# Expert weights held stationary in a sorted mixture of experts, with the up results turned

## The chip, the core and the metric

The program runs on one core of a Trainium2 chip. The core has a matrix engine (TensorE, PE in the profile), VectorE (DVE), ScalarE (ACT), GpSimd (POOL) and SyncE (SP), which here only issues transfers. Each has its own queue of instructions and they wait for one another by semaphores. SBUF is the on-chip memory, PSUM the small memory into which TensorE writes. The metric is the device time of one execution in microseconds (us); lower is better.

## The reference

The input is x of 4 sequences with 1024 tokens of 128 numbers, all in float32. Three blocks follow each other: half a feed-forward block, attention over a window of 64 tokens with learned pair weights, and the same half feed-forward block again.

```python
x = x + 0.5 * ffn(layernorm(x))
x = x + attention(layernorm(x))      # gelu of 64 pair differences per token and head
x = x + 0.5 * ffn(layernorm(x))

def ffn(x):                          # E = 8 experts, D = 128, F = 512
    xn = x * rsqrt(mean(x * x) + 1e-6) * rms_w
    scores = softmax(xn @ gate_w.T)
    e = argmax(scores)               # one expert for each token
    h = silu(xn @ W1[e] + b1[e])     # up: 128 -> 512
    return (h @ W2[e] + b2[e]) * max(scores)   # down: 512 -> 128
```

## The kernel before

The 4096 tokens are 32 tiles of 128. For the feed-forward block each token is sent to a place sorted by its expert, with an indirect transfer (L513), so that a tile of the sorted list holds tokens of one expert. Padding makes 40 tiles in the first pass (phase 0) and 48 in the second (phase 1): there the first three sequences are 32 tiles and the last one, which is routed later, 16 more.

Both passes go over the sorted tiles in slots. In slot c, `expert` on TensorE does the up product of tile c + 1, turns the tokens of tile c + 2, turns silu's result of tile c and does the down product of tile c - 1. The tile's tokens (128 columns) are the stationary operand of the up product and W1[e] (512 columns) streams through it, so that the result has tokens on the partitions and the 512 hidden numbers along the row (L1136). VectorE adds the bias b1, a row that was copied to all 128 partitions (tile YT, named B1S; L862), ScalarE applies silu (L576). The down product needs hidden numbers on the partitions, so TensorE turns the 128x512 block in four pieces (L1150), ScalarE copies the turned block from PSUM to SBUF (L580, tiles HST), and four products follow, with the turned pieces stationary and W2[e] streaming (L1157). VectorE adds b2 (L869) and GpSimd sends each row back to its token's place (L522). L857 is VectorE's copy of the turned tokens out of PSUM, scaled by rms_w.

In the second pass other work is put between the slots by a table of slot numbers (L47 to L50): the last strips of attention (`numerators`, `cproj`) in slots 6 to 12 on TensorE, after slot 13 the norm of the last sequence on VectorE, in slots 16 to 24 its routing, after the store of tile 26 its scatter on GpSimd, after slot 43 the sums of the first three sequences on VectorE. Tile 32 is the first that needs that scatter.

Attention writes its weights into a band layout in memory and reads them back in strips (`bands`, L435 and L448). All these transfers are issued by SyncE in order; the ones of the last unit stand ahead of the loads of the second pass's sorted tiles (L383):

```python
            load_biases(1)
            bands(UNITS - 1)

            sp.wait_ge(scattered, 16 * (TILES + EARLY))
            for n in range(SORTED[1]):
```

Of the kernel before, what the change touches and what calls it, by code (L numbers as in the profile page):

```python
# [5 lines left out]
def prog(nc, x, W_disp, W_val, rel_pos_emb, W_strain, W_pos, W_bond, W_dmg, b_dmg, W_dmg_out,  # L6
# [50 lines left out]
    with ctx:  # L57
# [52 lines left out]
        B1S = YT  # L110
# [13 lines left out]
        HST = [[AF[1][:, i * FF:(i + 1) * FF] for i in range(2)],  # L124
# [19 lines left out]
        COLS = sb("COLS", [P, E + 1])  # L144
# [27 lines left out]
        ROWS = AF[6][0:E + 1, T:T + D]  # L172
# [62 lines left out]
        h_turned = sem("h_turned")  # L235
        ht_ready = sem("ht_ready")
# [79 lines left out]
        def experts_of(engine, ph, i, c, held):  # L316

            for t in (c + 1, c - 1):
                if inside(ph, i, t) and t not in held:  # L320
                    held[t] = engine.value_load(EID[0:1, bass.ds(UNROLL * i + t, 1)], min_val=0, max_val=E - 1)  # L321
            return held.get(c + 1), held.get(c - 1)
# [7 lines left out]
        def _(sp):  # L330
            for b in range(B):
                sp.dma_start(X[:, b * TB:(b + 1) * TB, :],
                             x[b].rearrange("(n p) d -> p n d", p=P)).then_inc(x_loaded[b], 16)
                if b == 0:
                    sp.dma_start(ROWS[0:E, :], gate_w).then_inc(rows_loaded, 16)
                    sp.dma_start(ROWS[E:E + 1, :], rms_w.unsqueeze(0)).then_inc(rows_loaded, 16)

# [73 lines left out]
            def band_slot(v, n):  # L411

                return LTS_BW[n - 2] if v == UNITS - 1 and n >= 2 else BWF[n % 2]

# [11 lines left out]
            def bands(v):  # L426

                for op in ("w0", "w1", "w2", "w3", "r0", "w4", "w5", "r1", "w6", "w7", "r2", "r3"):
                    n = int(op[1])
                    if op[0] == "w":  # L430
                        sp.wait_ge(wt_ready, TB * v + n + 1)
                        for z in range(P // KEYS):
                            to = bass.AP(tensor=band_d.tensor, offset=(n * P + z * KEYS) * HH * BANDW,
                                         ap=[[HH * BANDW + 1, KEYS], [BANDW, HH], [1, HORIZON]])
# [637 lines left out]
        def _(pe):  # L1072
# [341 lines left out]
            for c in range(-2, SORTED[1] + 1):  # L1414
                if c == EARLY + E - 1:
                    pe.wait_ge(eid_ready, 3)
# [34 lines left out]
```

## Time and profile before

| | us |
|---|---|
| median of 3 executions | 1548.37 |
| lowest and highest | 1547.6, 1549.89 |
| the profiled execution's own time | 1545.71 |
| its span, first to last instruction | 1543.9 |
| TensorE busy in the span | 1078.8 (70%) |
| VectorE busy | 1107.0 (72%) |
| ScalarE busy | 1080.5 (70%) |
| GpSimd busy | 1058.8 (69%) |

The span has three parts: routing and the first pass until about 212 us, attention until about 1290 us, and the second routing with the second pass until the end. The sums over the span are shares of very different stages: GpSimd, ScalarE and VectorE have nearly all their busy time in attention, so for this change the two passes over the sorted tiles are to be read by themselves, with the chain of work that ended last, the timeline of one tile and the busy time in single stretches. The engine names with a q (DVEq, SPq) are the sequencers' own instructions, which are not counted as busy.

### The profile page before, as it was taken

The numbers are of one execution on the slowest core, as the hardware profiler recorded it, in microseconds if no ns is written. First come the engines' busy times: TensorE is split into PE (matmuls) and PEld (weight loads), VectorE is DVE, ScalarE is ACT, GpSimd is POOL, SyncE is SP. The second block draws the span as 40 slices with busy tenths as digits, with TensorE's granted clock in tenths as the row PEclk, the third lists the DMA queues.
The fourth block names the chain that finished last, engine by engine and source line by source line (L and its number), as shares of the span: only waits on it lengthen the run. The fifth ranks groups of instructions, "written<-read, shape, count | busy, mean of one in ns | idle before, by whom it ended". The sixth has DMA issues, their size and how long they took to land.

```text
span 1543.9 us, 23675 instructions
## 1 busy us (share of the span) xinstructions
PE 1078.8 (70%) x8994; PEld 538.0 (35%) x8995; DVE 1107.0 (72%) x1729; ACT 1080.5 (70%) x511; POOL 1058.8 (69%) x293
## 2 busy tenths in 40 slices
PE   5149943666768787877876886877787775168974
PEld 4126632111323323323322432332332344146653
DVE  7514457777897897987989789789798876325534
ACT  1014412999999989989999999998999961023431
POOL 0443312999899889979989989978998930612342
PEclk9999975999999889999999999989999996579987
DMA  9111151000353236037036134323604735941132
GB/s 317 36 46 51 50 204 57 1 0 0 108 75 93 73 67 136 1 110 140 26 110 110 56 110 74 92 72 68 136 1 116 159 116 172 140 98 32 42 96 87
DMA packets 131750, 134.24 MB, mean 87 GB/s; under 512 B 74553, under 2 KB 110786, under 8 KB 130370
## 3 DMA queue, kind: packets, MB, share of 16 engines
q1 hardware_dynamic: 126786, 122.83, 32.7%
q0 software_dynamic: 4864, 10.00, 2.2%
q8 instruction: 72, 1.18, 0.3%
q14 instruction: 28, 0.23, 0.1%
HBM read 76.36 MB, written 56.44 MB: 86 GB/s over the span
## 4 chain that ended last, share of the span: by engine, by line
POOL 42%; PE 19%; ACT 14%; issue 11%; DVE 10%; DMA 3%; SPq 1%; DVEq 0%; POOLq 0%; ACTq 0%
POOL A L539 39%; ACT A L601 6%; ACT A L607 6%; PE CT L1136 6%; PE ACC L1157 4%; POOL sorted_tokens L513 2%; PE ACC L1150 2%; DVE LT L745 1%; DMA band<-R 1%; DVE A L905 1%; DVE X L876 1%; PE ACC L1200 1%; DVE A L719 1%; PE MX L1251 1%; DVE RD L975 1%
## 5 line engine op out<-in xcount | busy, mean ns | idle before, releaser
L539 POOL TENSOR_TENSOR A<-DPAD 128x4092 f32<-128x4092 f32 (+5 forms) x96 | 691.9, 7228 | 71.1 <-PE ACC L1200 70.7
L1200 PE MATMUL ACC<-A,WSEL 128*32 128x512 f32 (+15 forms) x4032 | 505.2, 617 | 184.4 <-ACT A L601 154.8
L905 DVE SCALAR_TENSOR_TENSOR A<-SPAD,PCOL,CT 128x1022 f32<-128x1022 f32 (+15 forms) x504 | 596.9, 1246 | 47.6 <-PE ACC L1200 47.4
L601 ACT ACTIVATE A<-A,BDMG 128x3072 f32<-128x3072 f32 (+15 forms) x128 | 456.2, 3564 | 19.4 <-POOL A L539 18.8
L607 ACT ACTIVATE A<-A 128x3072 f32<-128x3072 f32 (+15 forms) x128 | 444.4, 3472 | 23.2 <-DVE A L905 23.2
L1200 PEld LDWEIGHTS ACC<-A,WSEL 128*32 128x32 f32 x4032 | 114.8, 112 | 461.4 <-issue 217.2
L539 POOL TENSOR_TENSOR A<-DPAD,DNOW 128x3072 f32<-128x3072 f32 (+3 forms) x32 | 218.4, 6825 | 58.9 <-DVE DPAD L889 50.2
L576 ACT ACTIVATE A<-A 128x512 f32<-128x512 f32 x88 | 55.4, 630 | 284.7 <-DVE A L862 284.7
L522 POOL DMA_INDIRECT expert_outputs<-A x88 | 85.3, 970 | 209.0 <-DVE A L869 203.3
L513 POOL DMA_INDIRECT sorted_tokens<-LT,A x64 | 62.3, 974 | 95.8 <-DVE A L828 76.9
L857 DVE TENSOR_SCALAR A<-ACC,COLS 128x128 f32<-128x128 f32 x48 | 16.8, 351 | 85.3 <-PE ACC L1143 80.7
L1136 PE MATMUL CT<-A 128*128 x96 | 57.7, 686 | 16.1 <-DVE A L857 15.8
L1270 PE MATMUL MX<-R,V 64*32 64x128 f32 (+1 forms) x2176 | 65.5, 262 | 2.8
L1251 PE MATMUL MX<-LT,SELROW 128*128 128x512 f32 x128 | 61.4, 625 | 4.1 <-DVE V L967 4.1
L1270 PEld LDWEIGHTS MX<-R,V 64*32 64x32 f32 x2176 | 52.5, 106 | 27.5 <-issue 17.6
L862 DVE TENSOR_TENSOR A<-CT,YT 128x512 f32<-128x512 f32 x88 | 60.0, 681 | 1.8 <-PE CT L1136 1.8
L857 DVE TENSOR_SCALAR A<-MX,COLS 128x128 f32<-128x128 f32 x40 | 14.0, 351 | 65.4 <-PE MX L1143 65.4
L975 DVE RECIPROCAL RD<-MX 128x512 f32<-128x512 f32 x16 | 53.5, 3347 | 7.3 <-PE MX L1251 7.2
L1150 PE MATMUL ACC<-IDENT,A 128*128 128x128 f32 x352 | 55.6, 283 | 1.4 <-ACT A L576 1.4
L914 DVE SCALAR_TENSOR_TENSOR LT<-LT,ACC 128x1024 f32<-128x1024 f32 x32 | 38.6, 1207 | 21.5 <-PE ACC L1200 20.5
L1150 PEld LDWEIGHTS ACC<-IDENT,A 128*128 128x128 f32 x352 | 43.3, 147 | 30.3 <-issue 24.8
L1157 PE MATMUL ACC<-A,SPAD 128*128 x384 | 52.9, 282 | 0.7 <-DVE A L869 0.7
(178 smaller groups left out, 1241.6 us busy)
## 6 DMA issues: line engine op xcount, KB each, us to landing
R<-band SPq DMA_DIRECT2D x32, 1024.0 KB, 7.7
exponentials<-LT SPq DMA_DIRECT2D x8, 2080.0 KB, 6.3
R<-exponentials SPq DMA_DIRECT2D x8, 2048.0 KB, 12.5
band<-R SPq DMA_DIRECT2D x128, 128.0 KB, 6.4
sorted_tokens<-R SPq DMA_DIRECT2D x2, 3096.0 KB, 13.4
A<-sorted_tokens SPq DMA_DIRECT2D x88, 64.5 KB, 1.9
YT<-in_L_ffn_b_dram SPq DMA_DIRECT2D x2, 2048.0 KB, 13.2
LT<-expert_outputs SPq DMA_DIRECT2D x8, 512.0 KB, 5.6
```

The lines of the kernel that those rows point to most:

```text
L513: pool.indirect_dma_start(out=xs_d, out_offset=bass.IndirectOffsetOnAxis(POS[:, n:n + 1], 0), in_=UID[:, n, :], in_offset=None).then_inc(s ...
L522: pool.indirect_dma_start(out=ys_d, out_offset=bass.IndirectOffsetOnAxis(XS[t % UNROLL][:, D:D + 1].bitcast(u32), 0), in_=YB[t % 4], in_of ...
L539: pool.tensor_tensor(DQ[m % 2][:, 0:n, lo:T], one, other, ALU.subtract).then_inc(diff_d, 1)
L601: act.activation(quad, quad, ACT.Gelu, bias=BDMG[:, :], scale=-1.0 if negated(m) else 1.0).then_inc(gelu_d, 1)
L607: act.activation(quad, quad, ACT.Gelu).then_inc(gelu_b, 1)
L905: last = dve.scalar_tensor_tensor(BQ[m % 2][:, i, lo:T], SPAD[:, PAD - back:PAD - back + T - lo], PCOL[:, HORIZON - 1 - j:HORIZON - j], SP ...
L1136: pe.matmul(CT[:, k * BANK:(k + 1) * BANK], XST[k], W1F[ph][:, bass.ds(e_up * FF, FF)], start=True, stop=True).then_inc(up_done, 1)
L1150: last = pe.transpose(ACC[0][:, at:at + P], HS_[ph][k][:, f * P:(f + 1) * P], IDENT[:, :])
L1157: last = pe.matmul(DOWN[ph][k], HST[ph][k][:, f * P:(f + 1) * P], W2F[ph][:, bass.ds(e_down * FF + f * D, D)], start=(f == 0), stop=(f == ...
L1200: last = pe.matmul(sums[32 * q:32 * q + 32, cols], WSEL[:, kind, k, :], src, start=(k == 0), stop=(k == 3), tile_position=(0, 32 * q), ski ...
L1251: last = pe.matmul(MX[half][:, :], SELROW[:, :], LT[hh][:, g, half * BANK:(half + 1) * BANK], start=(g == 0), stop=(g == GROUPS - 1))
L1270: return pe.matmul(MX[bank][32 * q:32 * q + 32, at:at + width], V[keys, blk, q, 16 * r:16 * r + 32], bands[keys, i, 4 * r + q, first:first ...
```

## The change

Before each up product ScalarE copies W1[e] of the tile (128x512) from the weights of all experts to one of two fixed places (W1C, which takes the room of HST). TensorE holds a quarter of it stationary and streams the turned tokens (128 columns) through it, four times. The result has hidden numbers on the partitions and tokens along the row, which is what the down product wants as its stationary operand. So the four turns, the copy L580 and a slot of the pipeline fall away: slot c is now up of tile c + 1, turning tokens of c + 2, down of c. The bias b1 becomes 32 columns of COLS, one for each expert and quarter, made by the first transpose from rows that a third small transfer loads; VectorE adds four columns, each over 128 tokens. The 2 MB broadcast of b1 is gone in both passes. VectorE's load of the expert number moves from the slot's start to between L857 and the bias, TensorE's to between the token turn and the down product, and ScalarE gets one ahead of its copy. `bands` of the last unit is issued by ScalarE ahead of its first slot of the second pass. The second pass turns its tokens into two PSUM places as the first does.

```diff
-        HST = [[AF[1][:, i * FF:(i + 1) * FF] for i in range(2)],
+        W1C = [[AF[1][:, i * FF:(i + 1) * FF] for i in range(2)],
                [SPAD[:, i * FF:(i + 1) * FF] for i in range(2)]]
...
-        COLS = sb("COLS", [P, E + 1])
+        COLS = sb("COLS", [P, E + 1 + E * FC])
+        B1C = COLS[:, E + 1:E + 1 + E * FC]
...
-        XT = [[MX[k][:, 0:P] for k in range(2)], [ACC[1][:, 0:P]] * 2]
-        DOWN = [[ACC[1][:, k * BANK:k * BANK + D] for k in range(2)], [ACC[1][:, BANK:BANK + D]] * 2]
-        DEPTH = (2, 1)
+        XT = [[MX[k][:, 0:P] for k in range(2)], [ACC[0][:, k * BANK:k * BANK + P] for k in range(2)]]
+        DOWN = [ACC[1][:, k * BANK:k * BANK + D] for k in range(2)]
...
+        def expert_of(engine, ph, i, t, held):
+            if t not in held:
+                held[t] = engine.value_load(EID[0:1, bass.ds(UNROLL * i + t, 1)], min_val=0, max_val=E - 1)
+            return held[t]
...
                     sp.dma_start(ROWS[E:E + 1, :], rms_w.unsqueeze(0)).then_inc(rows_loaded, 16)
+                    sp.dma_start(ROWS[E + 1:E + 1 + E * FC, :], b1.rearrange("e (c f) -> (e c) f", c=FC)
+                                 ).then_inc(rows_loaded, 16)
...
             def load_biases(ph):
-                sp.dma_start(B1S[:, :], b1.rearrange("e f -> (e f)").partition_broadcast(P)
-                             ).then_inc(ffn_loaded, 16)
...
             load_biases(1)
-            bands(UNITS - 1)
...
-            def silu(ph, i, c, held):
+            def expert(ph, i, c, held):
+                if inside(ph, i, c + 2):
+                    e = expert_of(act, ph, i, c + 2, held)
+                    later(up_done, act, ph, i, c + 2, 2)
+                    act.activation(W1C[ph][(c + 2) % 2], W1F[ph][:, bass.ds(e * FF, FF)], ACT.Copy).then_inc(w1_ready, 1)
                 if inside(ph, i, c + 1):
                     later(biased, act, ph, i, c + 1, 0)
-                    later(h_turned, act, ph, i, c + 1, 2)
+                    later(down_done, act, ph, i, c + 1, 2)
                     act.activation(HS_[ph][(c + 1) % 2], HB[(c + 1) % 2], ACT.Silu).then_inc(silu_done, 1)
-                if inside(ph, i, c):
-                    later(h_turned, act, ph, i, c, 0)
-                    later(down_done, act, ph, i, c, 2)
-                    act.activation(HST[ph][c % 2], ACC[0][:, (c % 2) * BANK:(c % 2 + 1) * BANK], ACT.Copy
-                                   ).then_inc(ht_ready, 1)
...
             gate_exponentials(1)
+            bands(act, UNITS - 1)
...
-                    dve.tensor_tensor(HB[k], CT[:, k * BANK:(k + 1) * BANK], B1S[:, bass.ds(e_up * FF, FF)],
+                    dve.tensor_tensor(HB[k].rearrange("p (f t) -> p f t", t=P),
+                                      CT[:, k * BANK:(k + 1) * BANK].rearrange("p (f t) -> p f t", t=P),
+                                      B1C[:, bass.ds(e * FC, FC)].unsqueeze(2).broadcast_to([P, FC, P]),
                                       ALU.add).then_inc(biased, 1)
...
-                    pe.matmul(CT[:, k * BANK:(k + 1) * BANK], XST[k], W1F[ph][:, bass.ds(e_up * FF, FF)],
-                              start=True, stop=True).then_inc(up_done, 1)
+                    for f in range(FC):
+                        last = pe.matmul(CT[:, k * BANK + f * P:k * BANK + (f + 1) * P], W1C[ph][k][:, f * P:(f + 1) * P],
+                                         XST[k], start=True, stop=True)
+                    last.then_inc(up_done, 1)
...
-                    for f in range(FC):
-                        at = k * BANK + f * P
-                        last = pe.transpose(ACC[0][:, at:at + P], HS_[ph][k][:, f * P:(f + 1) * P], IDENT[:, :])
-                    last.then_inc(h_turned, 1)
...
-                        last = pe.matmul(DOWN[ph][k], HST[ph][k][:, f * P:(f + 1) * P],
-                                         W2F[ph][:, bass.ds(e_down * FF + f * D, D)],
+                        last = pe.matmul(DOWN[k], HS_[ph][k][:, f * P:(f + 1) * P],
+                                         W2F[ph][:, bass.ds(e * FF + f * D, D)],
```

The first place is a slot in the middle of the first pass on TensorE, before. ISA is register work of the sequencer, CT the up result, MX the turned tokens, ACC of L1150 the turned hidden block and ACC of L1157 the down result.

```order
L321 TENSOR_LOAD A
L321 ISA x2
L1136 ISA [waits biased,xt_ready]
L1136 MATMUL CT<-R,A 128x512
L1143 MATMUL MX<-IDENT,A 128x128 [waits xt_ready,x_arrived5]
L1150 MATMUL ACC<-IDENT,A 128x128 [waits ht_ready,silu_done]
L1150 MATMUL ACC<-IDENT,A 128x128 x3
L1157 ISA [waits y_ready,ht_ready]
L1157 MATMUL ACC<-R,A 128x128
L1157 ISA
L1157 MATMUL ACC<-R,A 128x128
L1157 ISA
```

And the same slot in the changed program, where L1144 is the up product, L1152 the token turn and L1159 the down product.

```order
L1144 MATMUL CT<-A 128x128 [waits biased,w1_ready,xt_ready]
L1144 MATMUL CT<-A 128x128 x3
L1152 MATMUL MX<-IDENT,A 128x128 [waits xt_ready,x_arrived5]
L319 TENSOR_LOAD A
L319 ISA x2
L1159 ISA [waits y_ready,silu_done]
L1159 MATMUL ACC<-R,A 128x128
L1159 ISA
L1159 MATMUL ACC<-R,A 128x128
L1159 ISA
```

One product of 512 columns became four of 128, the four turns are gone, and the load of the expert number stands between the token turn and the down product, ahead of the wait for silu.

The second place is the same slot on VectorE, before: the down result's sum, the load, the turned tokens' copy, the bias.

```order
L321 TENSOR_LOAD A
L321 ISA x2
L857 TENSOR_SCALAR A<-MX,COLS 128x128 [waits up_done,x_turned]
L862 ISA [waits silu_done,up_done]
L862 TENSOR_TENSOR A<-CT,YT 128x512
L869 ISA [waits down_done]
L869 TENSOR_TENSOR A<-ACC,RD 128x128
```

In the changed program the slot begins with the tokens' copy (L861); L867 is the bias and L877 the down result's sum.

```order
L861 TENSOR_SCALAR A<-MX,COLS 128x128 [waits up_done,x_turned]
L319 TENSOR_LOAD A
L319 ISA x2
L867 ISA [waits silu_done,up_done]
L867 TENSOR_TENSOR A<-CT,COLS 128x512
L877 ISA [waits down_done]
L877 TENSOR_TENSOR A<-ACC,RD 128x128
```

The load stood ahead of the token copy and stands now behind it and ahead of the bias.

The third place is the end of the last unit's band transfers, on SyncE before, where the sorted tiles' loads come next.

```order
L435 DMA band<-R 64x8x64 [waits wt_ready]
L435 DMA band<-R 64x8x64
L448 DMA R<-band 128x2x1024 [waits lts_turned,band_written1,band_written0]
L448 DMA R<-band 128x2x1024 [waits lts_turned,band_written3,band_written2]
L383 DMA A<-sorted_tokens 128x129 [waits scattered]
L383 DMA A<-sorted_tokens 128x129 x7
```

In the changed program they stand on ScalarE, ahead of its first load of an expert number in the second pass, and L573 is the copy of W1.

```order
L335 DMA band<-R 64x8x64 [waits wt_ready]
L335 DMA band<-R 64x8x64
L335 DMA band<-R 64x8x64 [waits wt_ready]
L335 DMA band<-R 64x8x64
L348 DMA R<-band 128x2x1024 [waits lts_turned,band_written1,band_written0]
L348 DMA R<-band 128x2x1024 [waits lts_turned,band_written3,band_written2]
L319 TENSOR_LOAD A [waits ffn_loaded,eid_ready]
L319 ISA x2
L573 ISA [waits up_done]
L573 ACTIVATE SPAD<-A 128x512
```

SyncE's loads of the sorted tiles no longer stand behind the bands; ScalarE's first weight copy and first silu of the second pass do.

## Rows read from the trace of the kernel before

**Rows 1.** Chain that ended last, steady tiles: start us, us, what

```profile
1485.06 1.00 PE CT L1136 x2
1486.18 0.44 PE ACC L1150 x4
1486.61 0.89 PE ACC L1157 x8
...
1508.92 1.01 PE CT L1136 x2
```

**Rows 2.** Stretches: busy us of PE, PEld, DVE, ACT, POOL; granted clock; DMA

```profile
1430.00:1462.00 32.00, 28.36 (x168) 20.21 (x169) 18.54 (x67) 14.27 (x24) 9.68 (x10) 1.00 0.14 40
1477.00:1511.00 34.00, 34.00 (x207) 26.12 (x206) 17.08 (x41) 14.50 (x26) 12.62 (x13) 0.94 0.35 96
```

**Rows 3.** Chain that ended last, first pass over the tiles

```profile
119.21 0.93 PE CT L1136 x2
...
183.81 0.89 PE CT L1136 x2
...
208.00 2.24 DMA expert_outputs<-A
```

**Rows 4.** Timeline of one tile: start us, us, engine, line, operation

```profile
1488.29 0.27 PE L1143 MATMUL ACC<-IDENT,A 128*128 128x128 f32 x1
1488.61 0.35 DVE L857 TENSOR_SCALAR A<-ACC,COLS 128x128 f32<-128x128 f32 x1 [0.66 <-PE ACC L1143]
1488.84 1.06 PE L1157 MATMUL ACC<-A,SPAD 128*128 x8
1488.87 0.68 DVE L862 TENSOR_TENSOR A<-CT,YT 128x512 f32<-128x512 f32 x1
1489.59 0.63 ACT L576 ACTIVATE A<-A 128x512 f32<-128x512 f32 x1 [1.25 <-DVE A L862]
1490.04 0.29 DVE L869 TENSOR_TENSOR A<-ACC,DPAD 128x128 f32<-128x128 f32 x1 [0.49 <-PE ACC L1157]
```

**Rows 5.** Chain that ended last, second pass

```profile
1357.48 0.37 SPq L448
1357.90 4.64 DMA A<-sorted_tokens
...
1363.83 2.07 PE CT L1136 x2
...
1412.86 1.66 DVE A L719 x8
...
1462.08 0.97 POOL expert_outputs L522
...
1476.63 0.47 PE ACC L1143
...
1511.98 1.93 DVE X L876 x7
...
1519.29 0.36 DVE A L857
...
1531.75 2.25 DMA expert_outputs<-A
```

**Rows 6.** Line 321, the loads of expert numbers: ns min/median/max, first and last start

```profile
L321 DVEq TENSOR_LOAD <-A x96: 299/304/940, 97.6 to 1524.8; - x96
```

**Rows 7.** Lines 299 and 321 on VectorE's sequencer, 1487.5 to 1488.7 us

```profile
L299 DVEq EVENT_SEMAPHORE  x2: 21/21/21, 1488.3 to 1488.6; - x2
L321 DVEq TENSOR_LOAD <-A x1: 303/303/303, 1487.7 to 1487.7; - x1
```

**Rows 8.** Line 580, the copies that fall away

```profile
L580 ACT ACTIVATE SPAD<-ACC x48: 578/579/597, 1370.5 to 1528.2; 128x512 f32<-128x512 f32 x48
```

**Rows 9.** Chain that ended last, start of the program

```profile
1.82 3.20 DMA A<-in_L_ffn_rms_w_dram
```

**Rows 10.** Line 435, the band writes issued by SyncE

```profile
L435 SPq DMA_DIRECT2D band<-R x128: 574/642/5113, 442.3 to 1348.3; - x128
```

More of the change, by code:

```diff
@@ L314, in inside, with band_slot, bands @@
             return not isinstance(i, int) or 0 <= UNROLL * i + c < SORTED[ph]
[L316 to L322, printed above, removed]
+        def expert_of(engine, ph, i, t, held):
+            if t not in held:
+                held[t] = engine.value_load(EID[0:1, bass.ds(UNROLL * i + t, 1)], min_val=0, max_val=E - 1)
+            return held[t]
+        def band_slot(v, n):
+            return LTS_BW[n - 2] if v == UNITS - 1 and n >= 2 else BWF[n % 2]
+        def bands(queue, v):
+            for op in ("w0", "w1", "w2", "w3", "r0", "w4", "w5", "r1", "w6", "w7", "r2", "r3"):
+                n = int(op[1])
+                if op[0] == "w":
+                    queue.wait_ge(wt_ready, TB * v + n + 1)
+                    for z in range(P // KEYS):
+                        to = bass.AP(tensor=band_d.tensor, offset=(n * P + z * KEYS) * HH * BANDW,
+                                     ap=[[HH * BANDW + 1, KEYS], [BANDW, HH], [1, HORIZON]])
+                        queue.dma_start(to, WT[n % 4][z * KEYS:(z + 1) * KEYS, :, :]
+                                     ).then_inc(band_written[n % 4], 16)
+                else:
+                    for blk in (2 * n, 2 * n + 1):
+                        queue.wait_ge(band_written[blk % 4], 32 * (2 * v + blk // 4 + 1))
+                    if v == UNITS - 1 and n >= 2:
+                        queue.wait_ge(lts_turned, TB * UNITS)
+                    elif 4 * v + n - 1 > 0:
+                        queue.wait_ge(num_done, 4 * v + n - 1)
+                    if v == 0 and n == 0:
+                        queue.wait_ge(xs_cleared, 32)
+                    queue.dma_start(band_slot(v, n), band_d[2 * n:2 * n + 2].rearrange("i s c -> s i c")
+                                 ).then_inc(bw_loaded[n % 2], 16)
         block = ctx.enter_context(nc.Block())
@@ L456, in _ @@
                 skew(v, v % 2)
-                bands(v)
+                bands(sp, v)
             sp.wait_ge(d_used, QUADS * UNITS)
@@ L584, in _ @@
             gate_exponentials(0)
-            slots(act, lambda i, c, held: silu(0, i, c, held))
+            act.wait_ge(eid_ready, 1)
+            act.wait_ge(weights_ready, 6)
+            act.wait_ge(ffn_loaded, 16 * (E + 2))
+            slots(act, lambda i, c, held: expert(0, i, c, held))
             act.wait_ge(consts_ready, 1)
@@ L640, in _ @@
             gate_exponentials(1)
+            bands(act, UNITS - 1)
+            act.wait_ge(eid_ready, 2)
+            act.wait_ge(ffn_loaded, 2 * 16 * (E + 2))
+            held = {}
             for c in range(-2, SORTED[1] + 1):
-                silu(1, 0, c, None)
+                if c == EARLY + E - 2:
+                    act.wait_ge(eid_ready, 3)
+                expert(1, 0, c, held)
                 if c == TURN:
@@ L1039, in _ @@
                 task(m, 0, UNITS - 1, B - 1)
-            dve.wait_ge(ffn_loaded, 2 * 16 * (E + 3))
+            dve.wait_ge(ffn_loaded, 2 * 16 * (E + 2))
             held = {}
```

70 lines of the change are left out of this document (21 added, 49 removed).

## The prediction, made before the changed kernel ran

> **What bounds the kernel now.** I first read the chain that ended last, in each pass over the sorted tiles. In the steady part of the second pass it stays on TensorE: up product 1.00 us, turns of the hidden block 0.44, down product 0.89, and the up product again [rows 1]; ten tiles from 1485.06 to 1508.92 us make 2.386 us a tile. The busy time of the stretch agrees: TensorE 34.00 of 34.00 us, VectorE and ScalarE half of it, at a granted clock of 0.94 [rows 2]. The first pass is slower: its 24 looped tiles take from 119.21 to 183.81 us, 2.69 a tile [rows 3]. So what TensorE does in a slot is worth time here, and attention, between the passes, is not touched. Then I read one tile across the engines [rows 4], because with TensorE's share cut the steps from engine to engine may come to decide, and then the pass's ends and breaks [rows 3, 5].
>
> **TensorE's own work.** Off: four turns, 0.44 us a tile [rows 1]. The up product changes from 512 streamed columns in one piece to 128 columns in four pieces with a weight load each. That is exactly the form of the down product, 0.89 us [rows 1]; the old one is 0.86 at best. So TensorE goes from 2.30 to 0.89 + 0.11 (token turn, a quarter of 0.44) + 0.89 = 1.89 us a tile. If this were all, 88 tiles at 0.44 would save 39 us.
>
> The Trainium skill, "Perfetto Trace Analysis", section "Matmuls", says that larger matmuls are more efficient than smaller ones, which speaks against the four pieces. The down product's row puts the loss at 0.03 us a tile; were the rule strong enough to double that time, TensorE would need 2.78 us a tile and the change would lose.
>
> **The steps from engine to engine.** The same rows give the path of a tile after the change. From the start of its up product: 0.89 until the next tile's token turn starts; 0.32 from that (1488.29) to VectorE's token copy (1488.61); from there to the bias, before, 0.26 (1488.87); 0.72 from bias to silu (1489.59); 0.63 for silu and about 0.24 for the wait, the address and the first weight load until the down product's first matmul [rows 4]. New in it is VectorE's load of the expert number, now between token copy and bias. The load is 0.30 us on the sequencer [rows 6], and with the arithmetic and assertion behind it the block lasts from 1487.7 to 1488.3, about 0.63 [rows 7]. Does it run while the token copy waits? The last semaphore wait in that stretch stands at 1488.6 [rows 7]. It is for the silu of the tile before, which by the period was done at 1489.59 + 0.63 - 2.39 = 1487.83, and it starts only as the token copy starts (1488.61): VectorE's sequencer stands at the copy's wait. So the load begins with the copy, and the bias comes 0.82 after the copy instead of 0.26. Sum: 0.89 + 0.32 + 0.82 + 0.72 + 0.87 = 3.62 us from a tile's up product to its down product. The up product of tile c + 1 follows the down product of c - 1 by 0.89. So two slots cannot take less than 3.62 + 0.89 = 4.51: **2.26 us a tile**, above TensorE's 1.89. Against 2.386 this saves 0.13 and not 0.44; TensorE will idle before the down product, waiting for silu.
>
> ScalarE: the copy from PSUM that goes is 0.58 [rows 8], the weight copy that comes reads SBUF as silu does, 0.58 to 0.63. Its load of the expert number starts with silu of tile c (ScalarE waits like VectorE), so copy c + 2 is ready 0.63 + 0.17 + 0.63 = 1.43 us after silu's start, and the up product could start at 1.7. The down product of c occupies TensorE until 0.87 + 0.89 = 1.76. It is hidden, with 0.06 us to spare. No row shows a load on ScalarE; I bound it by 0.30 and 0.94, the middle and the longest of VectorE's [rows 6], and take the first. The bias with four broadcast columns has the same 512 elements; 0.68 [rows 4].
>
> In the loop the waits cost register work: 2.69 - 2.39 = 0.30 us a tile more than in the second pass. It stays, so 2.56.
>
> **First pass.** Start of the program: one more small load in front of the first transpose, which waited 3.20 us for the row load before it [rows 9]: between 0 and 1, I take +0.5. Tiles 0 to 8 start at half clock, where TensorE needs 2 x 1.89 = 3.8 us a tile, so little is won: -0.5. Loop: 24 x (2.69 - 2.56) = -3.1. From 183.81 to the last store at 208.00 are 24.2 us [rows 3]; after: 0.6 for the loop's end, 7 x 2.26, and from up product to store 3.62 - 1.2 (no next tile to wait for) + 1.2 (down product to VectorE's sum, 1488.84 to 1490.04 [rows 4]) + 0.6 = 4.6 with an uncertain 0.4, together 21.0: -3.2. Sum **-6.3 us**. The 2 MB broadcasts of b1 end nothing in the chain: 0.
>
> **Start of the second pass.** Now SyncE issues the last band read at 1357.48, then the tiles' loads; the first lands 4.64 us later and the first up product starts at 1363.83 [rows 5]. After: the tiles' loads no longer wait for this, but ScalarE does, since the weight copy and silu stand behind the same transfers. Its issues can take what SyncE's take, 0.57 to 5.11 us each [rows 10]. What waits behind them on ScalarE is all of the pass. I assume that they end at the same time: 1357.85 + 0.63 load + 0.17 + 0.63 copy + 0.3 = 1359.6, **-4.2**. The cover that is gone: if the tiles' loads compete with the last band writes, it is up to 4 less.
>
> The Trainium skill, "DMA: Bandwidth & Descriptors", section "Issuing engines are not separate DMA queues", says that transfers of different issuing engines share the same DMA engines and only issue time is saved. By it the band transfers land no earlier, and the gain is only SyncE's issue order, as above.
>
> **Through the second pass.** The first four tiles run at half clock (the up product at 1363.83 takes 2.07 [rows 5]), 3.8 us of TensorE a tile: +0.9. Eight steady tiles: -1.0. After each of three inserts of attention work the path has caught up and one slot is TensorE's 1.89: -1.1. The norm at 1412.86 stands now behind the sum of tile 13, not 12: +2.3, while that sum comes a slot and a copy earlier (2.39 + 0.44 + 0.58 = 3.4): -1.1 together. The norm starts 6.5 us earlier, and one more tile is then done, 2.3. Twelve tiles with routing on VectorE, -1.0. So the store of tile 26, 1462.08, comes **9.8 us earlier**. The scatter is behind it and tile 32 behind the scatter, 14.55 us later as before (1476.63) [rows 5]; TensorE idles longer there, and the gain of tiles 27 to 31 is lost. From the turn of tile 32 to the sums at 1511.98: 35.3 now. After: tile 32 at half clock, 1.8 (down product of tile 30) + 1.8 + 0.2 + 0.3 + 0.8 + 0.7 + 0.9 + 1.8 + 0.2 = 8.5, then 11 x 2.26 and 0.3: 33.7, -1.6. From the sums to the last store, 19.8 with five tiles. After, with four: 7.3 to the next token copy (1519.29), 8.7 for tiles 46 and 47, which begin at half clock, and 0.6: 16.6, -3.2 [rows 5]. Sum for the pass **-14.6**.
>
> Total: -6.3 - 14.6 = -20.9, that is 1523.0 of span, 1524.8 for the profiled execution (1.8 lies around the span). The median is 2.66 above that execution: **1527.5 us**.
>
> **The rivals.**
> 1. *The load runs ahead.* VectorE's number is loaded while the token copy waits, so the bias comes 0.26 after it. Then two slots take 3.06 + 0.89 = 3.95, 1.98 a tile. Of the 88 tiles about 60 are neither hidden by the scatter nor at half clock: 60 x 0.28 = 17 less, 1511. Against it stands the wait at 1488.6 [rows 7]. The Trainium skill, "Advanced Engine Details and Errata", section "Sequencer Loop", has an engine's instruction pushed into a queue where it waits while control work goes on, which would give this time. Chance 0.1.
> 2. *Small costs add.* 0.1 to 0.15 us more in each step that has only 0.06 to spare, on ScalarE or TensorE's sequencer, or bands that hold ScalarE 4 us longer: the steady tile stays near 2.39 and the breaks alone pay, 1536 (1532 to 1545). Chance 0.25.
> 3. *ScalarE becomes the bound, slower than before.* Its load, weight copy and silu form a ring of their own with the up product. If its load with address work takes 1.8 us instead of 0.8, the up product waits 1.0 in each second step, 0.5 a tile: 88 x 0.5 = 44 on top, less hidden parts, 1558. It turns slower where the load block passes about 1.35 us. The longest load of VectorE, 0.94 [rows 6], speaks for it, its middle, 0.30, against. Chance 0.08.
> 4. *Half clock.* TensorE is now busy 1.89 of 2.26, 84%. If the clock fell, a tile would take 3.8, and over 1560 would come of it. But from 1430 to 1462 us it was busy 28.36 of 32.00 and the clock stayed 1.00 [rows 2]. Chance 0.03.
>
> **How the numbers follow.** Forecast 0.54, with its own range from 1519 to 1535; rivals 0.1, 0.25, 0.08 and 0.03. About 0.2% (3 us) is what a measurement of this kernel can tell from no change: faster means under 1545.3. The upper end of rival 2 gives 0.04 to the same. So faster 0.85, same 0.05, slower 0.10. The range takes in most of rival 1 and of rival 2: 1512 to 1543.
>
> **What would show it.** Right: turns and L580 gone; four up matmuls 0.89 us; in the second pass 2.2 to 2.3 us a tile with TensorE idle about 0.35 before the down product and the chain passing over VectorE and ScalarE; a bias that starts 0.8 after the token copy; first up product near 1359.6; the sum of tile 26 about 10 us earlier, the scatter's gap as long as before or longer. Wrong: a bias 0.26 after the copy (rival 1), TensorE waiting for the weight copy (rival 3), or ScalarE's last band issue well after 1358.

## The result, and the profile after

| | before | changed | ratio, 95% interval |
|---|---|---|---|
| first comparison, median us (range) | 1547.98 (1545.44 to 1549.89) | 1525.59 (1521.35 to 1528.18) | 0.9854 [0.9823, 0.9885] |
| the same program again, other executions | 1545.18 (1541.49 to 1546.18) | 1520.50 (1518.58 to 1521.48) | 0.9839 [0.9822, 0.9855] |

The kernel became 22.4 us faster (1547.98 - 1525.59); the forecast was 20.9, a median of 1527.5. The ratios leave out one execution that ran at a much lower granted clock (the kernel "first and unrolled" of chip C, 1846.46 us at 0.616, against 0.91 in its others). The profiled execution took 1528.18 us with a span of 1526.3. First the page: busy time by engine, and the groups of the new expert slots (busy us, mean ns | idle before, releaser).

```profile
PE 1045.0 (68%) x9170; PEld 551.0 (36%) x9171; DVE 1109.8 (73%) x1729; ACT 1092.7 (72%) x512; POOL 1059.0 (69%) x293
...
L577 ACT ACTIVATE A<-A 128x512 f32<-128x512 f32 x88 | 55.4, 630 | 154.5 <-DVE A L867 152.3
...
L867 DVE TENSOR_TENSOR A<-CT,COLS 128x512 f32<-128x512 f32 x88 | 60.9, 692 | 45.6 <-issue 32.8
```

L867 is the bias, L577 silu, and in what follows L861 the token copy. Silu's idle time ends on the bias, and the bias's own idle time ends on "issue", not on TensorE: something on VectorE's sequencer is in the way. The chain that ended last shows it, in the steady tiles of the second pass (start us, us, what).

```profile
1471.78 1.15 PE ACC L1159 x8
1472.93 0.89 PE CT L1144 x8
1473.82 0.12 PE ACC L1152
...
1473.97 0.31 DVE A L861
...
1474.32 0.19 DVEq L319
...
1474.80 0.70 DVE A L867
...
1475.53 0.64 ACT A L577
...
1476.29 1.15 PE ACC L1159 x8
```

In [rows 1] the chain never left TensorE. Now it goes once around the engines in every two tiles: down product, up product, turn, token copy, expert number (L319), bias, silu, down product. From 1471.78 to 1476.29 us are 4.51 us for two tiles, 2.26 a tile. The timeline of the same stretch has the starts of single instructions, and what ended the idle time of TensorE.

```profile
1471.78 1.15 PE L1159 MATMUL ACC<-A 128*128 x8 [0.48 <-ACT A L577]
...
1472.77 1.06 PE L1144 MATMUL CT<-A,SPAD 128*128 128x128 f32 x8
...
1473.66 0.27 PE L1152 MATMUL ACC<-IDENT,A 128*128 128x128 f32 x1
...
1473.97 0.35 DVE L861 TENSOR_SCALAR A<-ACC,COLS 128x128 f32<-128x128 f32 x1 [0.60 <-PE ACC L1152]
...
1474.80 0.69 DVE L867 TENSOR_TENSOR A<-CT,COLS 128x512 f32<-128x512 f32 x1 [0.48 <-issue]
```

Copy to bias is 0.83 us, where [rows 4] had 0.26, and TensorE waits 0.48 us for silu before a down product. The load between them, seen on VectorE's sequencer from 1473.8 to 1474.9 us:

```profile
L319 DVEq TENSOR_LOAD <-A x1: 302/302/302, 1474.0 to 1474.0; - x1
```

It starts with the token copy (1473.97) and not before it: it did not run ahead while the copy waited. The busy times of three stretches (first pass, start and end of the second; columns as in [rows 2]):

```profile
124.00:197.00 73.00, 64.86 (x521) 59.09 (x520) 39.20 (x92) 37.78 (x60) 30.06 (x31) 1.00 0.18 52
1370.00:1400.00 30.00, 27.87 (x436) 24.98 (x435) 13.21 (x31) 11.34 (x18) 8.72 (x9) 1.00 0.16 44
1466.00:1498.00 32.00, 29.20 (x236) 27.81 (x236) 17.35 (x40) 16.38 (x26) 12.62 (x13) 0.95 0.37 103
```

TensorE is no longer busy all the time (29.20 of 32.00, before 34.00 of 34.00), and the granted clock stays at 1.00 (2.4 GHz) in the first two and at 0.95 in the third, where [rows 2] had 0.94. The chain at the two passes' ends and breaks, the counterpart of [rows 3, 5]:

```profile
119.90 0.89 PE CT L1144 x8
...
197.20 2.24 DMA expert_outputs<-A
...
1341.90 13.64 DMA band<-R
...
1357.46 2.05 PE CT L1144 x8
...
1450.40 0.97 POOL expert_outputs L519
...
1464.83 0.47 PE ACC L1152
...
1514.18 2.24 DMA expert_outputs<-A
```

Set against the same events of before, the time went here. The column "again" is the second profile of the same program; its events (and before's first copy and tile 32) are the starts of the same instructions.

| piece | forecast | measured | again |
|---|---|---|---|
| start of the program to the first token copy | +0.5 | +0.5 | +0.2 |
| tiles 0 to 8 | -0.5 | +0.2 | +0.2 |
| 24 looped tiles | -3.1 | -7.6 | -7.6 |
| end of the first pass | -3.2 | -3.5 | -3.5 |
| attention between the passes (untouched) | 0 | +1.7 | +1.7 |
| routing to the second pass's first up product | -4.2 | +2.4 | -3.9 |
| from there to the sum of tile 26 | -5.6 | -5.3 | -5.7 |
| scatter and restart | 0 | -0.1 | 0 |
| tile 32 to the end | -4.8 | -5.9 | -6.1 |
| sum (spans 1543.9, 1526.3, 1519.2) | -20.9 | -17.6 | -24.7 |

The sum of the forecast lies between the two profiles, which differ from each other by 7.1 us, 6.3 of it in one row: the start of the second pass. That row, the loop's row and the part of the expert number are what the experiments are about.

### The profile page after: what moved, and what is told of

Its sections match the earlier page's. It is cut to its first block, busy times and chain, and to the rows that moved or that the text cites. A ratio compares the mean times of both kernels' runs of the same rounds, so it can differ in the third digit from the quotient of the medians.

```text
span 1526.3 us, 24106 instructions
## 1 busy us (share of the span) xinstructions
PE 1045.0 (68%) x9170; PEld 551.0 (36%) x9171; DVE 1109.8 (73%) x1729; ACT 1092.7 (72%) x512; POOL 1059.0 (69%) x293
## 4 chain that ended last, share of the span: by engine, by line
POOL 43%; ACT 14%; PE 13%; DVE 12%; issue 11%; DMA 3%; DVEq 1%; ACTq 1%; POOLq 0%; SPq 0%
POOL A L536 40%; ACT A L600 6%; ACT A L606 5%; PE ACC L1159 3%; PE CT L1144 3%; POOL sorted_tokens L510 2%; DMA band<-R 2%; DVE A L867 2%; ACT A L577 1%; PE ACC L1202 1%; DVE LT L750 1%; DVE A L912 1%; DVE X L883 1%; DVE A L724 1%; PE MX L1253 1%
## 5 line engine op out<-in xcount | busy, mean ns | idle before, releaser
L1202 PE MATMUL ACC<-A,WSEL 128*32 128x512 f32 (+15 forms) x4032 | 505.1, 617 | 188.6 <-ACT A L600 158.8
L600 ACT ACTIVATE A<-A,BDMG 128x3072 f32<-128x3072 f32 (+15 forms) x128 | 456.2, 3564 | 20.0 <-POOL A L536 19.2
L1202 PEld LDWEIGHTS ACC<-A,WSEL 128*32 128x32 f32 x4032 | 114.1, 112 | 465.4 <-issue 216.3
L577 ACT ACTIVATE A<-A 128x512 f32<-128x512 f32 x88 | 55.4, 630 | 154.5 <-DVE A L867 152.3
L867 DVE TENSOR_TENSOR A<-CT,COLS 128x512 f32<-128x512 f32 x88 | 60.9, 692 | 45.6 <-issue 32.8
L573 ACT ACTIVATE SPAD<-A 128x512 f32 x48 | 30.2, 629 | 64.9 <-issue 63.1
L861 DVE TENSOR_SCALAR A<-ACC,COLS 128x128 f32<-128x128 f32 x48 | 16.8, 350 | 70.0 <-PE ACC L1152 69.8
L1144 PE MATMUL CT<-A,SPAD 128*128 128x128 f32 x384 | 57.4, 297 | 14.6 <-DVE A L861 12.6
L1159 PE MATMUL ACC<-A 128*128 x384 | 56.9, 294 | 11.5 <-ACT A L577 10.8
L1272 PEld LDWEIGHTS MX<-R,V 64*32 64x32 f32 x2176 | 52.5, 106 | 27.5 <-issue 17.6
L1144 PEld LDWEIGHTS CT<-A,SPAD 128*128 128x128 f32 x384 | 52.0, 210 | 16.7 <-DVE A L861 15.3
L1159 PEld LDWEIGHTS ACC<-A 128*128 128x128 f32 x384 | 49.7, 202 | 18.3 <-issue 18.0
L921 DVE SCALAR_TENSOR_TENSOR LT<-LT,ACC 128x1024 f32<-128x1024 f32 x32 | 38.6, 1206 | 21.7 <-PE ACC L1202 20.8
```

The lines of the kernel that those rows point to most:

```text
L600: act.activation(quad, quad, ACT.Gelu, bias=BDMG[:, :], scale=-1.0 if negated(m) else 1.0).then_inc(gelu_d, 1)
L867: dve.tensor_tensor(HB[k].rearrange("p (f t) -> p f t", t=P), CT[:, k * BANK:(k + 1) * BANK].rearrange("p (f t) -> p f t", t=P), B1C[:, ba ...
L1144: last = pe.matmul(CT[:, k * BANK + f * P:k * BANK + (f + 1) * P], W1C[ph][k][:, f * P:(f + 1) * P], XST[k], start=True, stop=True)
L1159: last = pe.matmul(DOWN[k], HS_[ph][k][:, f * P:(f + 1) * P], W2F[ph][:, bass.ds(e * FF + f * D, D)], start=(f == 0), stop=(f == FC - 1))
L1202: last = pe.matmul(sums[32 * q:32 * q + 32, cols], WSEL[:, kind, k, :], src, start=(k == 0), stop=(k == 3), tile_position=(0, 32 * q), ski ...
L1272: return pe.matmul(MX[bank][32 * q:32 * q + 32, at:at + width], V[keys, blk, q, 16 * r:16 * r + 32], bands[keys, i, 4 * r + q, first:first ...
```

## The experiments

Each kernel is the changed one with the edit shown, unless said otherwise. "Loop" is the mean tile from tile 8 to 32 of the first pass, "start" the time from the end of the second pass's routing to its first up product, "attention" the time from the first pass's last sum to the end of that routing; all are read from the traces as differences of starts.

| run | median us | ratio to before | loop | start | attention | span |
|---|---|---|---|---|---|---|
| before | 1547.98 | 1 | 2.692 | 50.9 | 1105.9 | 1543.9 |
| change | 1525.59 | 0.9854 | 2.373 | 53.3 | 1107.5 | 1526.3 |
| A: change again | 1520.50 | 0.9839 | 2.374 | 47.0 | 1107.5 | 1519.2 |
| A: number loaded first | 1500.91 | 0.972 [0.9703, 0.9736] | 2.065 | 47.1 | 1106.2 | 1497.8 |
| A: bands back on SyncE | 1523.05 | 0.9848 [0.982, 0.9877] | 2.373 | 51.7 | 1104.0 | 1522.3 |
| A: tiles on ScalarE | 1514.42 | 0.9808 [0.9792, 0.9825] | 2.373 | 46.3 | 1101.0 | 1511.4 |
| B: small copy | 1521.77, one run | | 2.373 | 51.7 | 1106.1 | 1519.9 |
| B: before, unrolled | 1541.04, one run | | 2.401 | 53.6 | 1105.9 | 1539.2 |
| B: change, unrolled | 1521.17, one run | | 2.270 | 51.7 | 1107.5 | 1519.3 |
| B: all moves | 1505.60 | 0.9718 [0.9694, 0.9742] | 2.069 | 50.3 | 1109.4 | 1505.3 |
| C: number first, again | 1500.20 | 0.9692 [0.967, 0.9715] | 2.065 | 47.4 | 1106.7 | 1499.4 |
| C: number behind bias | 1497.07 | 0.9693 [0.967, 0.9716] | 2.136 | 47.2 | 1101.8 | 1493.7 |
| C: first and unrolled | 1496.63 | 0.9683 [0.966, 0.9707] | 1.985 | 48.1 | 1101.7 | 1492.4 |

A, B and C are three chips; before had a median of 1545.18 on A, 1549.00 on B and 1547.24 on C. So only runs of one letter are compared by their times.

**The change again.** No edit. It was the base for its three neighbours and told how far two profiles of one program agree.

> The changed kernel as it is, beside the variants of this call. My theory of its steady tile (token copy, load of the expert number, bias, silu, down product: 3.62 us, and 0.89 behind it, in two slots) gives 2.26 us a tile in the second pass, as in its first profile. The rivals give the same here; it is the base of the next three. About 1526 us, 0.985 of the kernel before.

Measured: 1520.50 us. The loop (2.374), the second pass's tile (2.262) and the attention (1107.5) repeat to 0.1 us; the start does not (47.0 against 53.3).

**The number loaded at the head of the slot.** VectorE then waits anyway, for the token turn.

```diff
             def expert(ph, i, c, held):
+                if inside(ph, i, c + 1):
+                    expert_of(dve, ph, i, c + 1, held)
                 if inside(ph, i, c + 2):
```

> Only VectorE's load of the expert number moves, from between token copy and bias to the slot's start, where the kernel before has it. My theory: the load stood on the path with its whole block, so the bias starts 0.26 us behind the token copy instead of 0.83, two slots take 3.06 + 0.89 us, and a steady tile of the second pass takes 1.98 us instead of 2.26. About 60 of 88 tiles gain 0.28: 17 us less than the changed kernel. Rival (the path is set by ScalarE's load and weight copy, or by TensorE's sequencer): the bias starts earlier and the tile stays at 2.2 us or above, at most 4 us less.

Its timeline in the second pass:

```profile
1451.81 0.35 DVE L863 TENSOR_SCALAR A<-ACC,COLS 128x128 f32<-128x128 f32 x1 [0.60 <-PE ACC L1154]
...
1452.08 0.68 DVE L869 TENSOR_TENSOR A<-CT,COLS 128x512 f32<-128x512 f32 x1
```

The bias (L869 here) starts 0.27 us after the copy, and the median falls by 19.6 us against the change on the same chip. The up products of the steady part follow each other by 2.05 and 1.90 us in turn, 1.98 a tile, as expected; one longer slot (2.41 us here, 3.07 in the second profile of this kernel, where TensorE waits for a sorted tile's load of 6.87 us) raises the mean over the stretch to 2.02 and 2.08. So the load was on the path, at full length, once in two tiles. Of the span's 21.4 us the first pass gives 13.5 (7.4 in the loop, 3.9 in tiles 0 to 8), the second 6.6, the attention 1.3.

Not all of the 3.9 us in tiles 0 to 8 are the load's. In the change the up product of tile 2 still takes 1.71 us, about twice the later 0.89. In the kernel "tiles on ScalarE" below, whose first pass has the same code as the change, the same product takes 0.89 already:

```profile
105.45 1.71 PE CT L1144 x8
```

```profile
104.40 0.89 PE CT L1147 x8
```

There tiles 0 to 8 take 19.9 us, against 21.7 in the change and 17.8 with the number first. So up to 1.8 of the 3.9 come from when TensorE's products become short, and that differed between programs with equal code at this place. The granted clock is 1.00 from 96 to 120 us in both kernels and does not show this change of pace. This is also the test of rival 1 turned round: had the sequencer run ahead of the waiting token copy, this edit would have changed nothing.

The Trainium skill, "Advanced Engine Details and Errata", section "Sequencer Loop", has an engine instruction pushed into a queue, where it waits for its semaphore, and control instructions executed by the sequencer itself. Read as a promise that the load runs ahead of a waiting copy, it is not what VectorE did here: 0.83 us with the load between, 0.27 without, and the measurement decides.

**The bands back on SyncE.** This undoes the queue part of the change alone.

```diff
             load_biases(1)
+            bands(sp, UNITS - 1)
...
             gate_exponentials(1)
-            bands(act, UNITS - 1)
```

> The last unit's band transfers stand on SyncE again, ahead of the tiles' loads; all else is the changed kernel. Theory: on ScalarE the bands took 44.4 us from first to last issue against 37.5 before, because the tiles' loads ran beside them on the same DMA engines; back on SyncE they take about 37.5 again, the first tile lands 4 to 5 us later and the first up product of the second pass comes 2 us earlier than in the changed kernel: 2 us less, in the time hard to see, in the profile clear. Rival (the move hides the tiles' landing, as I predicted): 4 us more.

Chain at the start of the second pass, the change on chip A first, then this kernel:

```profile
1336.78 12.20 DMA band<-R
...
1350.90 2.05 PE CT L1144 x8
```

```profile
1335.92 9.24 DMA band<-R
...
1345.64 5.16 DMA A<-sorted_tokens
...
1352.00 2.08 PE CT L1144 x8
```

With the bands on SyncE the start takes 51.7 us instead of 47.0: the move is worth 4.7 us on this chip, near the prediction's term (4.2). What I expected of this run, 2 us less, was wrong; its rival, 4 more, came. The view of transfers shows what the first profile had in its place. Issue to landing, median us, between 1290 and 1360 us; the change's first profile, then this kernel:

```profile
band<-R ACTq DMA_DIRECT2D x16, 128.0 KB, 13.2
A<-sorted_tokens SPq DMA_DIRECT2D x8, 64.5 KB, 10.5
```

```profile
band<-R SPq DMA_DIRECT2D x16, 128.0 KB, 10.6
A<-sorted_tokens SPq DMA_DIRECT2D x8, 64.5 KB, 4.6
```

Where the tiles' loads stand behind the bands on one queue (before, this kernel, and before unrolled) the last band write before the last read takes 9.12, 9.24 and 10.06 us. In the eight runs with the bands on ScalarE and the tiles' loads beside them it takes 12.20 to 13.64. That the tiles' loads cause the 3 us is not shown. In the next kernel they run beside the bands too, only with the queues exchanged, and there the last band write takes 10.13 us (11.42 in "all moves"):

```profile
band<-R SPq DMA_DIRECT2D x16, 128.0 KB, 11.0
A<-sorted_tokens ACTq DMA_DIRECT2D x8, 64.5 KB, 6.8
```

And the whole sequence, from the first band issue to the last read, does not grow by them on chip A: 37.5 to 37.8 us in all four kernels, with either order. On chip B it was 42.4 us for the change unrolled, 41.6 for "all moves" and 39.6 for before unrolled, on chip C 37.9 to 38.8, and in the first profiles 44.0 for the change and 37.2 for before. The Trainium skill, "DMA: Bandwidth & Descriptors", section "Issuing engines are not separate DMA queues", says that transfers issued by different engines share the same DMA engines; the tiles' landing, 6.6 us (chip A) and 10.5 us (first profile) beside the bands against 4.6 behind them, agrees. The net of the move was therefore -4.7 us (A), -1.9 (B: 53.6 to 51.7) and +2.4 in the first pair. The time difference of the two kernels (1523.05 against 1520.50, overlapping ranges) is smaller than the 4.7, since the attention was 3.5 us shorter in the one with the bands on SyncE.

**Also the first tiles' loads on ScalarE**, as it waits there in any case; the bands stay on SyncE as in the last edit.

```diff
             sp.wait_ge(scattered, 16 * (TILES + EARLY))
-            for n in range(SORTED[1]):
+            for n in range(UNROLL, SORTED[1]):
...
-            bands(act, UNITS - 1)
+            act.wait_ge(scattered, 16 * (TILES + EARLY))
+            for n in range(UNROLL):
+                act.dma_start(XS[n], xs_d[n * P:(n + 1) * P, :]).then_inc(x_arrived[n], 16)
```

> The band transfers on SyncE as in the kernel before, and the first eight tiles' loads of the second pass on ScalarE, as soon as the tokens are scattered, so that neither engine's queue puts the bands ahead of the expert work. Theory: what held the start was that ScalarE stood behind the last band read; now the first up product waits for the scatter and a tile's landing alone, at about 1352 instead of 1357.5 us, so 5 us less than the changed kernel. Rival (the DMA engines are full until the bands are done, whoever issues): the tiles land no earlier than 1355 and the gain is under 2 us.

The start is 46.3 us, 0.7 less than with the change's own order: which of the two queues has which transfers hardly matters, that they are two does. The 5 us that I expected were reckoned from the first profile's 53.3. The median is 6.1 us lower all the same, and 6.5 us of span come from the attention and 1.8 from tiles 0 to 8 of the first pass, whose code is the same in both. This is not a gain of the edit; more on it below.

**A small weight copy.** ScalarE copies 8 columns instead of 512, so the up product uses weights of an earlier tile for the rest.

```diff
-                    act.activation(W1C[ph][(c + 2) % 2], W1F[ph][:, bass.ds(e * FF, FF)], ACT.Copy).then_inc(w1_ready, 1)
+                    w = FF if isinstance(i, int) and UNROLL * i + c + 2 < 2 else 8
+                    act.activation(W1C[ph][(c + 2) % 2][:, 0:w], W1F[ph][:, bass.ds(e * FF, w)], ACT.Copy).then_inc(w1_ready, 1)
```

> ScalarE copies 8 columns of W1 instead of 512 for every tile but the first two, so the up products of the other tiles use stale weights: the copy costs about 0.2 us instead of 0.63, all waits stay. My theory: the weight copy has 0.06 us to spare in the steady tile and is hidden, so the second pass stays at 2.26 us a tile and the first at 2.37. Rival (ScalarE's ring of load, weight copy and silu sets the slot): 0.2 us a tile less, 2.05, and about 15 us less in all.

The copy (L574 here) takes 208 ns in the view by tile, and the chain keeps its period:

```profile
L574 ACT ACTIVATE SPAD<-A x10: 208/208/210, 1469.9 to 1489.8; 128x8 f32 x10
```

```profile
1469.97 1.15 PE ACC L1160 x8
...
1474.50 1.15 PE ACC L1160 x8
```

4.53 us for two tiles, as with the full copy; the loop stays at 2.373. The full copy of 0.63 us is hidden. Rival 3 has no ground in the copy; its other part, ScalarE's load, is moved in "all moves" below.

**Both kernels without the hardware loop.** The first pass is written out in each.

```diff
-            for i in (0, None, LOOPS):
...
+            held = {}
+            for c in range(-2, SORTED[0] + 1):
+                slot(0, c, held)
```

> The kernel before with the first pass's hardware loop written out on TensorE, VectorE and ScalarE. Theory A: the 0.30 us a tile that its looped tiles cost over the second pass is register work of the waits on TensorE's sequencer and the double loads at each round's start; written out they fall away, 2.39 to 2.40 us a tile, 7 us less. Theory B: it belongs to the first pass's data movement (stores and loads of tiles), and stays: 2.69.

> The changed kernel with the same loop written out. Theory A: here TensorE's sequencer works while the array waits for silu, so of the loop's 0.30 us only a part lies on the path; 2.37 us a tile fall to the second pass's 2.26, 2.6 us less in all, against 7 in the kernel before. Theory B (the loop's cost is the same for any body): it was 0.30 in both and the looped tile falls by 0.30 to 2.07.

The chain of the first pass, before unrolled, then the change unrolled:

```profile
130.83 0.86 PE CT L1130 x2
...
133.13 1.01 PE CT L1130 x2
```

```profile
130.65 1.15 PE ACC L1153 x8
131.80 0.89 PE CT L1138 x8
...
132.92 1.15 PE ACC L1153 x8
```

The loop costs before 2.692 - 2.401 = 0.29 us a tile, and the changed kernel only 2.373 - 2.270 = 0.10. The chains say where. Before, the chain from 119.21 to 183.81 us has 5.5 us of "issue" ahead of TensorE's up products; unrolled, the same tiles have 0.02. In the changed kernel's loop the number's load has come onto the chain, on VectorE. Before, then the change:

```profile
145.70 0.93 issue
```

```profile
139.81 0.31 DVEq L319
```

I read it so: in before the loop's register work stood between the instructions of TensorE, the bound; now each engine of the ring idles between its turns and does most of it then, which no run tests by itself. My "it stays" was wrong: it added to a bound a cost that belongs to one engine, after that engine had ceased to be the bound. The 0.19 us between the two costs, 24 times, are 4.6 us: the miss of the loop's row (7.6 against 3.1).

**All moves together:** the number first, the bands on SyncE and tiles on ScalarE, and ScalarE's own number loaded one slot earlier, behind its weight copy.

```diff
+                if inside(ph, i, c + 3) and c < (UNROLL if ph == 0 else SORTED[1]):
+                    expert_of(act, ph, i, c + 3, held)
                 if inside(ph, i, c + 1):
                     later(biased, act, ph, i, c + 1, 0)
```

> Together: VectorE's load of the expert number at the slot's start, ScalarE's behind the weight copy and one tile ahead, the band transfers on SyncE and the first eight tiles' loads of the second pass on ScalarE. Theory: with the bias early the steady tile was 2.03 us, of which 1.89 is TensorE's own and the path asks for 1.98; ScalarE's load is hidden already and taking it away gives nothing. So 2.03 us a tile again and 1500 us or 1 to 2 less. Rival (ScalarE is the last 0.1): 1.90 to 1.95 us a tile and 1494.

A ratio of 0.9718, no better than the number first alone (0.972 on A, 0.9692 on C). The loop is 2.069 against 2.065: ScalarE's load was hidden already, which leaves rival 3 no ground there either. The 1505.60 us are 5.6 above what I expected; the start (50.3) and the attention (1109.4) are each 3.2 us longer than with the number first on chip A.

**The number first, again, and two variants on chip C:** the load behind the bias, one tile ahead, and the load first in the unrolled form.

> The variant with VectorE's load at the slot's start once more, as the base for the next two on the same chip: 2.06 us a looped tile, 2.03 or a little less a steady tile of the second pass, 0.972 of the kernel before. The rivals give the same.

```diff
                                       ALU.add).then_inc(biased, 1)
+                if inside(ph, i, c + 2) and c < (UNROLL if ph == 0 else SORTED[1]):
+                    expert_of(dve, ph, i, c + 2, held)
```

> VectorE's load stands right behind the bias, one tile ahead, and not at the slot's start. If the load at the slot's start is fully covered by the wait for the token turn (theory), both give the same tile, 2.03 us, and the same time. Rival (at this pace the load again delays the token copy, as VectorE's queue has only 0.1 us to spare): behind the bias it is free, 1.95 us a tile, 4 us less.

> Load first, and the first pass's loop written out. By what writing out gave the changed kernel (0.10 us a tile) the looped tiles fall from 2.06 to about 1.96 us, 2.4 us less in all, the best of all variants: about 0.970 of the kernel before. Rival (TensorE's 1.89 us and its sequencer hold it already): 2.06 stays.

The gain of the load's place repeats (0.9692). Behind the bias it is as good in the median but not in the loop (2.136, where I had expected no difference); its 5.7 us of span less than the first variant's are mostly attention (4.9). Unrolled, the first pass's chain lies on TensorE alone:

```profile
122.17 0.89 PE CT L1140 x8
...
124.23 0.89 PE CT L1140 x8
126.13 0.89 PE CT L1140 x8
```

1.98 us a tile, the 1.98 of rival 1, 0.09 above TensorE's own 1.89. It is slower than the 1.96 that I expected. The loop's part is 24 x 0.08 = 1.9 us; the rest of what separates it from "number first, again" is attention (5.0). The intervals overlap, so I do not call it faster than that one. It beats before by 3.2% and the change as well.

**What stays open: the attention.** Its code is untouched in all these kernels, and it took 1101.0 to 1109.4 us: nearly the same in two profiles of one program (1107.5 twice; number first, 1106.2 and 1106.7), different between programs. The chain of the change on chip A, then TensorE's timeline, then the chain of "tiles on ScalarE", at the same place of the work:

```profile
523.22 6.39 issue
```

```profile
525.91 3.63 PE L1202 MATMUL ACC<-A,WSEL 128*32 128x509 f32 x16 [5.11 <-ACT A L600]
```

```profile
518.69 4.68 issue
```

A hole of 6.39 us against one of 4.68. The chain has five such holes, each about 6.4 or 4.68 us long: four long and one short in the change, three and two in "tiles on ScalarE". They are holes of GpSimd, which waits there for TensorE's L1202, and this for ScalarE's L600. The sums of GpSimd's wait between 210 and 1280 us (us, times, longest), the change and then "tiles on ScalarE":

```profile
POOL A L536 <- PE ACC L1202: 81.2, 41, 6.4
POOL A L537 <- PE ACC L1205: 74.6, 42, 6.4
```

This wait is 74.6 to 83.4 us in the thirteen traces, and the attention without it is 1025.8 to 1026.6 us in every one. So all of the difference lies in it. Why ScalarE comes later for TensorE in one program than in another, whether by the code's place in memory or by the phase of the engines to each other, no run here tells. I made no kernel that moves only the code; it stays open, and it sets a floor of several us under any claim on a small edit of this kernel.

## Why the prediction was right, and where it was not

**Right, and shown.** Turns and PSUM copy are gone. The four pieces of the up product take 0.89 us, the down product's row, against 0.86 for the old form, so the rule of the Trainium skill that larger matmuls are more efficient ("Perfetto Trace Analysis", "Matmuls") was worth 0.03 us here, as taken. The bias came 0.83 us after the copy (forecast 0.82), the steady tile took 2.26 (forecast 2.26), TensorE waits 0.48 us before a down product (forecast about 0.35), the weight copy is hidden, the clock did not fall. Moving the load, and nothing else, gives 19.6 us, where rival 1 had 17 as its price. The extra is mostly in tiles 0 to 8 (3.9 us, up to 1.8 of them not the load's) and in the attention (1.3). I had held that at half clock only TensorE's work counts there, and taken -0.5 for these tiles, which did not come: +0.2; only the first three up products were long.

**Right in sum, off in its links.** From up product to down product the links measure 0.89 + 0.31 + 0.83 + 0.73 + 0.76 = 3.52, not 3.62 (silu to down product is 0.76, not 0.87), and from down product to the next up product 0.99 (1471.78 to 1472.77), not 0.89: after the wait for silu the eight matmuls of the down product take 1.15 us in the timeline, where those that follow without a wait take 1.06. The two misses of 0.1 cancel.

**Mis-sized.** "The loop's extra of 0.30 stays": it was 0.10 in the changed kernel, so the loop's term was -7.6 instead of -3.1. Written as what it was, register work on the engine that was the bound, it would have been costed against the new bound.

**Mis-sized, and depending on the execution.** The start of the second pass, -4.2: -3.9 on chip A, confirmed there by undoing it (4.7), but +2.4 in the first profile. I had put "up to 4 less" beside it for competition; the last band write did become about 3 us longer, but the whole band sequence 44.0 instead of 37.2 us was outside that. What of it is the order of queues and what the chip is not settled.

**Not foreseen.** The untouched attention moved by +1.7 us. The closeness of the median (1.9 us from the forecast) is therefore in part luck: in the first profile the loop gained 4.5 us more than forecast, and the start lost 6.6 us and the attention 1.7 against it. The profiled pair itself differs by 17.6 us of span, the medians by 22.4, and on chip A the profiled difference was 24.7.

**The rivals.** Rival 1 fell by the change's own rows and by the first experiment; rival 2's steady tile of 2.39 did not appear, though its bands that hold ScalarE longer did; rival 3 fell by the small copy and by the earlier load in "all moves"; for rival 4, the granted clock was 1.00 in two stretches of the passes and 0.95, before 0.94, in the third.

## What to carry to other kernels

When work is taken from the engine that bounds, write out the ring of steps from engine to engine over two slots before counting the saving: here the turns' 0.44 us a tile of TensorE were removed and 0.13 arrived in the steady tile of the second pass. A value loaded from memory into an engine's registers costs its whole block of address work where it stands between two dependent instructions; put it at a place where that engine waits anyway, which here nearly doubled the gain of the change (from 1.6% to 2.8%). What a hardware loop costs depends on which engine is the bound (0.29 us a tile before, 0.10 after): count it against the bound after the change, not against the time.

## What the runs showed of the hardware that I had not expected

- A load of a number into VectorE's registers that stands behind a waiting copy starts with the copy (1474.0 and 1473.97 us), not before.
- The last band write took 9.1 to 10.1 us with the tiles' loads behind it on SyncE's queue, 12.2 to 13.6 us issued by ScalarE with these loads beside it, and 10.1 and 11.4 us with the two queues exchanged. The same sequence of band transfers took 37 to 44 us from one chip or execution to the next.
- The same hardware loop costs 0.29 us a tile where TensorE is the bound and 0.10 where a ring over three engines is.
- Code that was not edited took 1101.0 to 1109.4 us, by program more than by execution (repeats agreed within 0.5 us), and all of it is GpSimd's wait for TensorE (74.6 to 83.4 us).
